# Causal scores of an attention stage: full tiles against late and early query tiles

## The chip, the cores and the metric

The kernel runs on one core of a Trainium2 chip. The metric is the device time of one execution in microseconds; the number for a kernel is the median of its runs. A profiled execution is one further run whose instructions were recorded; its span goes from the first to the last instruction of the core.

## The reference, cut to what matters

The whole is one transformer layer over x of shape (8, 128, 512): batch 8, 128 tokens, 512 features.

```
a = x @ cond_weight[adapter]                     # one 512x512 weight per batch element
q, k, v = a @ wq.T, a @ wk.T, a @ wv.T           # 32 query heads, 8 key/value heads, head size 16
q, k = rope(q), rope(k)
scores = q @ k.T / sqrt(16)                      # 4 query heads share a key head
masked = where(k_pos <= q_pos, scores, NEG)      # causal
attn = softmax(masked)                           # all 128 tokens lie within the allowed budgets
x = x + (attn @ v) @ wo.T
x = x + ffn(x @ W.T + b + lora(x))               # gated, 4-bit weights with scales, low-rank parts
```

With 128 tokens the top-chunk and budget masks of the attention allow every causal key, so the softmax is plain causal softmax. The kernel needs, for each head and query, the maximum over the causal keys, to subtract it ahead of the exponential.

## The kernel before, in words

The batch is split in two halves (i = 0, 1) of four batch elements, so a half has 512 tokens, one PSUM bank wide. A half passes through: adapter matmul, projection (six tiles t = 0..5: k, four query tiles, v), attention, output projection, second linear layer, feed-forward. Arrays are held with features on partitions and tokens along the row. Query tile j (0..3) holds for each of the 8 key heads g its query head j; partitions 0-63 hold key heads 0-3 and partitions 64-127 key heads 4-7 (r = 0, 1).

Matrix products keep accuracy by splitting a float32 value into a rounded high part and a rest. For the maxima alone, only the high parts are used: `sq` holds the rounded queries, `sk` the rounded keys four times, each time with the rows of other key heads set to zero (`k_masked`), so that one matmul of 64 rows gives four key heads side by side.

**Scores for the maxima** (`scores`, TensorE). For a batch b and a query tile j, two units r = 0, 1: the stationary operand is 128 queries of one tile, the moving one 4 x 128 keys, 512 columns, into one of three banks (`S_BANK`). A first matmul of the same shape adds the causal mask (`maskr`, two rank-64 factors), a second the scores. That makes eight units per batch. VectorE reduces each bank to 4 maxima per partition (`maxima`, L716) into `mx`. After eight, TensorE transposes `mx` (`turn_max`, L967), VectorE negates it into `shift` (`store_shift`, L727), and SP copies it by two DMAs (`load_shift`, L320) into row 3 of each 64-row half of `q4`. `ORDER` lists units and turns; `bank_read` makes a unit wait for the read of the unit three places ahead.

**Turned scores** (`scores_turned`, L983). With keys on partitions and queries of one key head along the row, 512 columns, one matmul takes the split key, the split query and the shift row together (`k4`, `q4`; 24 packing DMAs issued by SP, L296 to L305, fill their rows). ScalarE takes the exponential out of three banks (L488), POOL cuts the causal triangle (L626), TensorE multiplies by the values (`values`, L996) and by ones (`sums`, L1006), VectorE takes reciprocals (L736), POOL normalises (L609).

**Order.** Every engine runs a program written by hand. After the last projection tile TensorE issues the eight units of batch 0 with filler matmuls (`keep_warm`, L886) between, then the turn and four units of batch 1 (`FIRST` = 13 entries of `ORDER`). Loop b then alternates: two turned scores, two units, two turned scores, two units, values and sums of batch b-1, the turn, two turned scores, two units, two turned scores, two units, values and sums of batch b. VectorE reads in the same order, with the four reciprocals of b-1 in pairs between the last reads. A loop's first turned score waits for the shift row of its batch. On SP, the shift row of batch 0 is followed by eight adapter loads (each with a register load ahead of it), in half 0 also by two weight loads, and then by the shift rows of batches 1 to 3.

**Ahead of attention.** VectorE rotates tile after tile (`rotate`: two products and a shuffle, L692 to L701), POOL adds (`rope_sum`, L583) and later takes the rest of the split (`q_lo`, L589), ScalarE rounds (`q_hi`, L454). POOL's order is sum 0, sum 1, rest 0, sum 2, rest 1, sum 3, rest 2, rest 3.

## Time and profile before

| what | value |
|---|---|
| median of three runs | 402.25 us (400.89 to 404.22) |
| the profiled execution | 405.43 us, its span 402.6 us |
| mean granted TensorE clock | 0.961 of full |
| TensorE busy | 370.1 us, 92% of the span |
| VectorE busy | 235.7 us, 59% |
| ScalarE busy | 157.5 us, 39% |
| GpSimd (POOL) busy | 155.4 us, 39% |

The page gives the span in 40 equal slices, with a digit for each engine's busy tenths, the granted clock in tenths and the DMA rate; then groups of instructions by line with busy time, mean duration and the idle time in front of them with what ended it. The chain of waits follows the work that ended last back to the start. A timeline lists one engine's instructions in order of time, equal neighbours merged: start, duration, engine, line, operation, operands, count, and in brackets the idle time before and who released it. "PEld" is TensorE's weight load, "SPq" the queue on which SyncE issues DMAs.

### The profile page before, as it was taken

To read this page: it belongs to the slowest core of one execution; us is meant where nothing else is said; L and a number is where in the kernel's file an instruction comes from. 1 tells how busy PE (TensorE), PEld (TensorE's weight loads), DVE (VectorE), ACT (ScalarE), POOL (GpSimd) and SP (SyncE) were. 2 spreads that over 40 slices of the span, in tenths; PEclk is the share of its full clock that TensorE was granted. 3 is DMA by queue.
4 is the path that set the end of the run, shared out by engine and by line. 5 is a ranking of instruction groups with operands and counts; after the bars stand their busy time and mean duration, and the time that the engine had idled before them with its cause. 6 is when DMAs were issued, how large, how long until landed. Compare 5 with 4: busy or idle time off the path is not lost.

```text
span 402.6 us, 5121 instructions
## 1 busy us (share of the span) xinstructions
PE 370.1 (92%) x1856; PEld 260.0 (65%) x1856; DVE 235.7 (59%) x361; ACT 157.5 (39%) x274; POOL 155.4 (39%) x154
## 2 busy tenths in 40 slices
PE   6999987889989999999999997988899999999893
PEld 2988432223777888887899853422287788888682
DVE  0068685844635579995422777583531548999315
ACT  1256144442633267673002322445331326676200
POOL 6035953566760013324033372457765001424200
PEclk9899989988989999999999998896999999999999
DMA  7953731003213634345084272000502043433002
GB/s 224 409 184 129 264 88 69 3 1 106 87 55 126 241 104 147 115 131 211 0 240 180 78 285 70 15 2 3 209 22 84 0 156 118 145 112 124 0 0 105
DMA packets 21130, 46.72 MB, mean 116 GB/s; under 512 B 2674, under 2 KB 8690, under 8 KB 19826
## 3 DMA queue, kind: packets, MB, share of 16 engines
q1 hardware_dynamic: 18514, 45.28, 32.0%
q10 hardware_dynamic: 2592, 1.13, 1.1%
q8 instruction: 14, 0.23, 0.2%
q14 instruction: 10, 0.08, 0.1%
HBM read 36.31 MB, written 2.10 MB: 95 GB/s over the span
## 4 chain that ended last, share of the span: by engine, by line
PE 72%; DVE 9%; DMA 5%; POOL 5%; issue 3%; ACT 2%; SPq 2%; ACTq 1%; DVEq 0%; POOLq 0%
PE bank L1118 10%; PE bank L1117 10%; PE bank L879 6%; PE bank L880 5%; PE bank L881 5%; PE bank L1147 4%; PE bank L1148 4%; PE bank L1006 4%; PE bank L910 4%; DVE nrm L736 3%; PE bank L996 3%; DMA bias<-in_c_b_dram 3%; PE bank L1122 2%; PE bank L886 2%; PE bank L956 2%
## 5 line engine op out<-in xcount | busy, mean ns | idle before, releaser
L1117 PE MATMUL bank<-arena,wf 128*128 128x512 f32 x176 | 68.5, 389 | 0.0
L1118 PE MATMUL bank<-arena,wf 128*128 128x512 f32 x176 | 68.5, 389 | 0.0
L626 POOL TENSOR_SCALAR_AFFINE_SELECT slots<-slots 128x512 f32<-128x512 f32 x64 | 38.8, 635 | 41.2 <-ACT slots L488 41.1
L488 ACT ACTIVATE slots<-bank 128x512 f32<-128x512 f32 x64 | 33.7, 603 | 47.1 <-PE bank L983 47.0
L716 DVE TENSOR_REDUCE mx<-bank 128x4 f32<-128x512 f32 x64 | 41.0, 682 | 17.2 <-PE bank L960 16.6
L517 ACT ACTIVATE wf<-stage 128x512 fp32r<-128x512 int32 x32 | 20.1, 634 | 57.7 <-PE bank L1122 40.4
L646 POOL TENSOR_TENSOR xc<-slots,xc 128x512 fp32r<-128x512 f32 x8 | 11.0, 1375 | 78.7 <-ACT xc L534 78.7
L736 DVE RECIPROCAL nrm<-bank 128x128 f32<-128x128 f32 x32 | 28.1, 916 | 21.5 <-PE bank L1006 21.5
L1118 PEld LDWEIGHTS bank<-arena,wf 128*128 128x128 f32 x176 | 33.0, 188 | 6.9
L1117 PEld LDWEIGHTS bank<-arena,wf 128*128 128x128 f32 x176 | 33.0, 188 | 6.9
L836 DVE SCALAR_TENSOR_TENSOR slots<-slots 128x512 f32<-128x512 f32 x22 | 32.7, 1485 | 0.8
L646 POOL TENSOR_TENSOR arena<-slots,arena 128x512 fp32r<-128x512 f32 x14 | 19.9, 1424 | 29.6 <-ACT arena L534 29.6
L825 DVE TENSOR_SCALAR wf<-stage 128x512 fp32r<-128x512 int32 x34 | 17.3, 517 | 20.8 <-PE bank L1148 13.6
L983 PE MATMUL bank<-arena,k 64*128 64x512 f32 x64 | 23.5, 526 | 4.3 <-ACT slots L488 2.9
L956 PE MATMUL bank<-maskr 64*128 64x512 f32 x64 | 22.2, 487 | 3.6 <-DVE mx L716 3.4
L983 PEld LDWEIGHTS bank<-arena,k 64*128 64x128 f32 x64 | 10.1, 207 | 23.0 <-ACT slots L488 10.3
L1147 PE MATMUL bank<-arena,wf 128*128 128x512 f32 x56 | 22.2, 397 | 2.8 <-DVE wf L825 2.8
L1006 PE MATMUL bank<-slots,ones 128*32 128x512 f32 x128 | 20.0, 701 | 2.3 <-DVE nrm L736 2.3
L1148 PE MATMUL bank<-arena,wf 128*128 128x512 f32 x56 | 21.8, 390 | 0.0
L996 PE MATMUL bank<-slots,vpad 128*32 128x512 f32 x128 | 20.0, 697 | 2.0 <-POOL slots L626 2.0
L886 PE MATMUL bank<-warm 128*128 128x512 bf16 x64 | 19.5, 442 | 1.1 <-DVE warm L651 1.1
L848 DVE SCALAR_TENSOR_TENSOR slots<-bank,slots 128x512 f32<-128x512 f32 x22 | 15.2, 692 | 7.3 <-ACT slots L542 7.3
(137 smaller groups left out, 774.2 us busy)
## 6 DMA issues: line engine op xcount, KB each, us to landing
stage<-in_gu_q_dram SPq DMA_DIRECT2D x22, 512.0 KB, 3.8
stage<-in_dn_q_dram SPq DMA_DIRECT2D x10, 512.0 KB, 3.2
raw<-in_cond_w_dram SPq DMA_DIRECT2D x4, 1024.0 KB, 8.4
arena<-arena SPq DMA_DIRECT2D x16, 256.0 KB, 2.5
stage<-in_cond_w_dram SPq DMA_DIRECT2D x3, 1024.0 KB, 7.6
arena<-slots SPq DMA_DIRECT2D x8, 256.0 KB, 2.4
stage<-in_c_w_dram SPq DMA_DIRECT2D x2, 1024.0 KB, 4.8
out_dram<-slots SPq DMA_DIRECT2D x8, 256.0 KB, 4.9
```

Source lines behind the costliest of these rows:

```text
L488: nc.scalar.activation(slots[:, n, :], bank[ST_BANK[(8 * b + n) % 3]][:, :], ACT.Exp, scale=QK_SCALE).then_inc(s_exp, 1)
L626: nc.gpsimd.affine_select(out=p, in_=p, compare_op=ALU.is_ge, fill=0.0, base=0, pattern=[[0, GROUPS], [1, S]], channel_multiplier=-1).then ...
L716: nc.vector.tensor_reduce(mx[:, b % 2, 4 * t:4 * t + 4, j], bank[at][:, :].rearrange("p (g k) -> p g k", g=4), AX_X, ALU.max).then_inc(s_m ...
L736: nc.vector.reciprocal(nrm[:, b % 2, S * j:S * j + S], bank[1][:, S * j:S * j + S]).then_inc(s_rec, 1)
L836: nc.vector.scalar_tensor_tensor(out=u, in0=th, scalar=0.5, in1=u, op0=ALU.mult, op1=ALU.mult).then_inc(s_h, 1)
L983: mm(ps[:, :], k4[rows, g % 4, tokens], q4[rows, g % 4, :, tokens], start=True, stop=True).then_inc(s_ST, 1)
L996: last = mm(bank[0][32 * m:32 * m + 32, :], vpad[:, b, 2 * m + c, :], slots[:, ST_ORDER.index(2 * m + c), :], start=(c == 0), stop=(c == 1 ...
L1006: last = mm(bank[1][32 * m:32 * m + 32, :], ones2[:, c, :], slots[:, ST_ORDER.index(2 * m + c), :], start=(c == 0), stop=(c == 1), tile_po ...
L1117: mm(ps[w][:, :], wt[:, w, k, :], xb[:, 0, k, :], start=(k == 0), stop=False)
L1118: mm(ps[w][:, :], wt[:, w, k, :], xb[:, 1, k, :], start=False, stop=(k == KB - 1))
L1147: mm(bank[4 + o][:, :], wt, hid(n, 0), start=(n == 0), stop=False)
L1148: last = mm(bank[4 + o][:, :], wt, hid(n, 1), start=False, stop=(n == I_TILES - 1))
```

## The change

Per batch the eight units become six. **Late 0 and late 1** (each r = 0, 1): the stationary operand is queries 64 to 127 of two query tiles (2 x 64 = 128), the moving one all 4 x 128 keys; the mask is added on keys 64 to 127 only, 256 columns. **Early** (r = 0, 1): queries 0 to 63, keys 0 to 63 only; two score matmuls of 256 columns (tiles 0 and 1, tiles 2 and 3) share one bank, with one mask matmul of 512 columns. The stationary layout needs a copy `sp2` of the rounded queries, with the tiles interleaved by half tiles: four ScalarE copies per half (`q_pair`). The mask's query factor is held twice per part (`maskd`, 256 columns), its key factor in `maskr`. VectorE reduces a late bank to 4 and an early bank to 8 maxima per partition. The transposed maxima have another order, so the shift row is copied by four DMAs of half the size instead of two. On POOL the last rope sum moves ahead of the rest of tile 1. On TensorE the late 0 units of batch 0 are issued ahead of the last projection tile (v), and wait there for the copies of tiles 0 and 1; one group of filler matmuls between units falls away. In the loops the pair of units behind the second pair of turned scores falls away, and the reads on VectorE follow suit.

```diff
--- before.py
+++ after.py
...
-ORDER = [x for b in range(NB) for x in [("scores", 8 * b + n) for n in range(8)] + [("max", b)]]
-FIRST = 13
+PARTS = ("late 0", "late 1", "early")
+ORDER = [x for b in range(NB) for x in [(part, b, r) for part in PARTS for r in range(2)] + [("max", b, 0)]]
+FIRST = 11
...
-        maskr = sb("maskr", [P, 2, S], F32R)
+        maskr = sb("maskr", [P, 1, S], F32R)
+        maskd = sb("maskd", [P, 2, S], F32R)
...
-        mx = sb("mx", [P, 2, NKV, GROUPS], F32)
+        mx = sb("mx", [P, 2, 2, 2, PAIRS, 2], F32)
...
+        sp2 = arena[:, 2048:4096].rearrange("p (q b h j n) -> p q b h j n", q=2, b=NB, h=2, j=2)
...
-        maskf = slots_flat[:, 3584:3584 + 2 * S]
+        maskf = slots_flat[:, 3584:3584 + 3 * S]
...
         def f(ap):
...
+        def scores_to(n):
+            return len([x for x in ORDER[:n + 1] if x[0] != "max"])
...
         def wi(m):
...
                     for r in range(2):
...
-                        sp.dma_start(f(q4[row:row + 1, :, :, S * b:S * b + S]),
-                                     f(shift[4 * GROUPS * r:4 * GROUPS * r + 4 * GROUPS, b % 2, :])
-                                     ).then_inc(s_srow[b % 2], 16)
+                        for h in range(2):
+                            at = 16 * r + 8 * h
+                            sp.dma_start(f(q4[row:row + 1, :, :, S * b + 64 * h:S * b + 64 * h + 64]),
+                                         f(shift[at:at + 8, b % 2, :])).then_inc(s_srow[b % 2], 16)
...
                 def load_w2():
...
         def _(act):
             for b in range(1, NB):
...
-            for dst, src in ((keyrow[:, :], key_rows), (maskf[:, 0:S], mask_q), (maskf[:, S:2 * S], mask_k)):
+            for dst, src in ((keyrow[:, :], key_rows), (maskf[:, 0:2 * S], mask_q), (maskf[:, 2 * S:3 * S], mask_k)):
...
             def project_hi(k):
...
-            nc.scalar.activation(maskr[:, :, :].rearrange("p a n -> p (a n)"), maskf, ACT.Copy).then_inc(s_maskr, 1)
+            nc.scalar.activation(maskd[:, :, :].rearrange("p a n -> p (a n)"), maskf[:, 0:2 * S], ACT.Copy).then_inc(s_maskr, 1)
+            nc.scalar.activation(maskr[:, 0, :], maskf[:, 2 * S:3 * S], ACT.Copy).then_inc(s_maskr, 1)
...
             for dst, src in ((rope[:, :, :], rope_tab), (eyef[:, :], eye),
...
+                def q_pair(j):
+                    act.wait_ge(s_qhi, i * GROUPS + j + 1)
+                    nc.scalar.activation(sp2[:, j // 2, :, :, j % 2, :].rearrange("p b h n -> p (b h) n"),
+                                         f(sq[:, j, :]).rearrange("p (b n) -> p b n", b=2 * NB),
+                                         ACT.Copy).then_inc(s_qpair, 1)
...
                 for g in range(4):
...
-                for j in range(GROUPS):
-                    q_hi(j)
+                for jp in range(2):
+                    q_hi(2 * jp)
+                    q_hi(2 * jp + 1)
+                    q_pair(2 * jp)
+                    q_pair(2 * jp + 1)
...
                 rope_sum(1)
                 q_lo(0)
                 rope_sum(2)
+                rope_sum(3)
                 q_lo(1)
-                rope_sum(3)
                 q_lo(2)
                 q_lo(3)
                 if i == 0:
...
-                def maxima(s):
-
-                    b, j, t = s // 8, s % 8 // 2, s % 2
-                    at = S_BANK[ORDER.index(("scores", s)) % 3]
-                    dve.wait_ge(s_S, i * 32 + s + 1)
-                    nc.vector.tensor_reduce(mx[:, b % 2, 4 * t:4 * t + 4, j],
-                                            bank[at][:, :].rearrange("p (g k) -> p g k", g=4),
-                                            AX_X, ALU.max).then_inc(s_max, 1)
+                def maxima(n):
+                    part, b, r = ORDER[n]
+                    dve.wait_ge(s_S, i * 6 * NB + scores_to(n))
+                    ps = bank[S_BANK[n % 3]][:, :]
+                    if part == "early":
+                        to = mx[:, b % 2, r, 0, :, :].rearrange("p m j -> p j m")
+                        ps = ps.rearrange("p (j m k) -> p j m k", j=2, m=PAIRS)
+                    else:
+                        to = mx[:, b % 2, r, 1, :, PARTS.index(part)]
+                        ps = ps.rearrange("p (m k) -> p m k", m=PAIRS)
+                    nc.vector.tensor_reduce(to, ps, AX_X, ALU.max).then_inc(s_max, 1)
...
                 def store_shift(b):
...
-                    at = S_BANK[ORDER.index(("max", b)) % 3]
+                    at = S_BANK[ORDER.index(("max", b, 0)) % 3]
                     if b > 1:
-                        dve.wait_ge(s_srow[b % 2], 32 * (2 * i + b // 2))
+                        dve.wait_ge(s_srow[b % 2], 64 * (2 * i + b // 2))
                     elif i:
-                        dve.wait_ge(s_srow[b % 2], 32 * 2 * i)
+                        dve.wait_ge(s_srow[b % 2], 64 * 2 * i)
...
                 def read(n):
...
-                    kind, at = ORDER[n]
-                    (maxima if kind == "scores" else store_shift)(at)
+                    kind, b, _ = ORDER[n]
+                    if kind == "max":
+                        store_shift(b)
+                    else:
+                        maxima(n)
...
                 for n in range(FIRST):
...
                 for b in range(NB):
-                    read_next(2)
                     read_next(2)
                     read_next(1)
                     for at in (0, 2):
...
                 def bank_read(n):
...
                     if n >= 3:
-                        kind, at = ORDER[n - 3]
-                        if kind == "scores":
-                            pe.wait_ge(s_max, i * 32 + at + 1)
+                        kind, b, _ = ORDER[n - 3]
+                        if kind == "max":
+                            pe.wait_ge(s_shift, i * NB + b + 1)
                         else:
-                            pe.wait_ge(s_shift, i * NB + at + 1)
-
-                def scores(s):
-
-                    b, j = s // 8, s % 8 // 2
-                    n = ORDER.index(("scores", s))
+                            pe.wait_ge(s_max, i * 6 * NB + scores_to(n - 3))
+                def scores(n):
+                    part, b, _ = ORDER[n]
+                    early = part == "early"
                     if b == 0:
-                        pe.wait_ge(s_maskr, 1)
+                        pe.wait_ge(s_maskr, 2)
...
-                        pe.wait_ge(s_qhi, i * GROUPS + j + 1)
-                    tokens = slice(S * b, S * b + S)
-                    for r in range(2):
-                        rows = slice(64 * r, 64 * r + 64)
-                        bank_read(n + r)
-                        mm(bank[S_BANK[(n + r) % 3]][:, :], maskr[rows, 0, :], maskr[rows, 1:2, :].broadcast_to([64, GROUPS, S]),
-                           start=True, stop=False)
-                    for r in range(2):
-                        rows = slice(64 * r, 64 * r + 64)
-                        mm(bank[S_BANK[(n + r) % 3]][:, :], sq[rows, j, tokens], sk[rows, :, tokens],
-                           start=False, stop=True).then_inc(s_S, 1)
+                        pe.wait_ge(s_qpair, i * GROUPS + (4 if early else 2 * PARTS.index(part) + 2))
+                    ps = [bank[S_BANK[(n + r) % 3]][:, :] for r in range(2)]
+                    rows = [slice(64 * r, 64 * r + 64) for r in range(2)]
+                    if early:
+                        for r in range(2):
+                            bank_read(n + r)
+                            mm(ps[r], maskd[rows[r], 0, :], maskr[rows[r], 0:1, 0:64].broadcast_to([64, 8, 64]),
+                               start=True, stop=False)
+                        for jp in range(2):
+                            for r in range(2):
+                                last = mm(ps[r][:, 256 * jp:256 * jp + 256],
+                                          sp2[rows[r], jp, b, 0, :, :].rearrange("p j n -> p (j n)"),
+                                          sk[rows[r], :, S * b:S * b + 64], start=False, stop=(jp == 1))
+                                if jp == 1:
+                                    last.then_inc(s_S, 1)
+                    else:
+                        jp = PARTS.index(part)
+                        for r in range(2):
+                            bank_read(n + r)
+                            mm(ps[r], sp2[rows[r], jp, b, 1, :, :].rearrange("p j n -> p (j n)"),
+                               sk[rows[r], :, S * b:S * b + S], start=True, stop=False)
+                        for r in range(2):
+                            mm(ps[r].rearrange("p (m k) -> p m k", m=PAIRS)[:, :, 64:S], maskd[rows[r], 1, :],
+                               maskr[rows[r], 0:1, 64:S].broadcast_to([64, PAIRS, 64]),
+                               start=False, stop=True).then_inc(s_S, 1)
...
                 def turn_max(b):
-                    n = ORDER.index(("max", b))
+                    n = ORDER.index(("max", b, 0))
...
-                    pe.wait_ge(s_max, i * 32 + 8 * b + 8)
+                    pe.wait_ge(s_max, i * 6 * NB + 6 * b + 6)
...
-                                        mx[:, b % 2, :, :].rearrange("p g j -> p (g j)"),
+                                        mx[:, b % 2, :, :, :, :].rearrange("p r h m j -> p (r h m j)"),
...
                 def scores_turned(s):
...
                     if b == 0:
...
                     if s % 8 == 0:
-                        pe.wait_ge(s_srow[b % 2], 32 * (2 * i + b // 2 + 1))
+                        pe.wait_ge(s_srow[b % 2], 64 * (2 * i + b // 2 + 1))
                     if s >= 3:
...
+                def issue(n):
+                    kind, b, r = ORDER[n]
+                    if kind == "max":
+                        turn_max(b)
+                    elif r == 0:
+                        scores(n)
                 for t in range(2, PROJ):
+                    if t == PROJ - 1:
+                        issue(0)
                     for k in range(KB):
                         project(t, k)
...
-                for s in range(0, 8, 2):
-                    scores(s)
-                    if s < 6:
-                        keep_warm(WARM[3], 5)
+                issue(2)
+                keep_warm(WARM[3], 5)
+                issue(4)
...
-                def issue(n):
-                    kind, at = ORDER[n]
-                    if kind == "max":
-                        turn_max(at)
-                    elif at % 2 == 0:
-                        scores(at)
-
-                for n in range(8, FIRST):
+                for n in range(6, FIRST):
...
                     pair(b, 0)
...
                     pair(b, 1)
-                    issue_next(2)
                     if b:
...
+    mask_q = np.concatenate([mask_q[:, :64], mask_q[:, :64], mask_q[:, 64:], mask_q[:, 64:]], axis=1)
...
```

## Rows read from the trace of the kernel before

**Rows 1.** the page: span, granted clock, DMA rate (40 slices of the span)

```profile
span 402.6 us, 5121 instructions
...
PEclk9899989988989999999999998896999999999999
...
GB/s 224 409 184 129 264 88 69 3 1 106 87 55 126 241 104 147 115 131 211 0 240 180 78 285 70 15 2 3 209 22 84 0 156 118 145 112 124 0 0 105
```

**Rows 2.** timeline of PE: first turned scores, and the turned maxima of half 1

```profile
52.69 0.50 PE L983 MATMUL bank<-arena,k 64*128 64x512 f32 x2
...
63.34 0.50 PE L983 MATMUL bank<-arena,k 64*128 64x512 f32 x2 [1.29 <-DMA arena<-shift]
...
242.64 0.27 PE L967 MATMUL bank<-eyef,mx 128*32 128x128 f32 x1 [0.79 <-DVE mx L716]
...
246.83 0.79 PE L983 MATMUL bank<-arena,k 64*128 64x512 f32 x2
```

**Rows 3.** the chain of waits, half 0: start us, us, what

```profile
59.61 3.69 DMA arena<-shift
```

**Rows 4.** timeline of PE and of DVE, loop 1 of half 1

```profile
256.80 0.50 PE L983 MATMUL bank<-arena,k 64*128 64x512 f32 x2
...
257.99 1.05 PE L956 MATMUL bank<-maskr 64*128 64x512 f32 x2
...
259.20 1.06 PE L996 MATMUL bank<-slots,vpad 128*32 128x512 f32 x8
...
260.08 1.04 PE L1006 MATMUL bank<-slots,ones 128*32 128x512 f32 x8
...
267.19 0.50 PE L983 MATMUL bank<-arena,k 64*128 64x512 f32 x2
...
261.58 1.75 DVE L736 RECIPROCAL nrm<-bank 128x128 f32<-128x128 f32 x2
...
264.40 1.75 DVE L736 RECIPROCAL nrm<-bank 128x128 f32<-128x128 f32 x2
```

**Rows 5.** timeline of PE, end of loop 2 in half 1

```profile
275.41 1.68 PE L1006 MATMUL bank<-slots,ones 128*32 128x512 f32 x8 [0.25 <-DVE nrm L736]
```

**Rows 6.** the page's groups: busy us, mean ns, idle before

```profile
L716 DVE TENSOR_REDUCE mx<-bank 128x4 f32<-128x512 f32 x64 | 41.0, 682 | 17.2 <-PE bank L960 16.6
```

**Rows 7.** timelines of ACT, DVE, POOL and PE, entry of half 1

```profile
227.66 2.57 ACT L449 ACTIVATE wf<-khi,keyrow 128x512 fp32r<-128x512 f32 x4
...
232.08 0.63 ACT L454 ACTIVATE arena<-slots 128x512 fp32r<-128x512 f32 x1 [1.16 <-POOL slots L583]
...
234.27 0.74 DVE L701 STREAM_SHUFFLE slots<-nrm 128x512 f32<-128x512 f32 x1
...
235.77 1.27 POOL L583 TENSOR_TENSOR slots<-slots 128x512 f32<-128x512 f32 x1
...
235.58 0.61 PE L886 MATMUL bank<-warm 128*128 128x512 bf16 x2
```

**Rows 8.** timeline of SP's DMA issues, half 1

```profile
240.19 0.60 SPq L305 DMA_DIRECT2D arena<-slots  x1
...
243.26 1.22 SPq L320 DMA_DIRECT2D arena<-shift  x2
...
250.97 0.38 SPq L313 DMA_DIRECT2D loraB<-in_c_B_dram  x1
```

**Rows 9.** DMA issues: count, KB each, median us to landing

```profile
arena<-shift SPq DMA_DIRECT2D x16, 8.0 KB, 1.8
```

**Rows 10.** windows: each engine's busy us (count), PEclk, DMA share, GB/s

```profile
81.20:84.60 3.40, 3.40 (x19) 0.70 (x11) 0.70 (x1) 0.00 (x0) 1.65 (x3) 0.50 0.00 0
...
251.80:255.20 3.40, 3.40 (x16) 1.64 (x16) 2.11 (x5) 2.17 (x4) 2.44 (x4) 0.50 0.11 30
```

**Rows 11.** timeline of PE, values and sums of loop 2, half 0

```profile
80.65 1.49 PE L996 MATMUL bank<-slots,vpad 128*32 128x512 f32 x8 [0.66 <-POOL slots L626]
...
81.95 1.93 PE L1006 MATMUL bank<-slots,ones 128*32 128x512 f32 x8
```

More of the change, by code:

```diff
@@ L207, in adaln_attn_ffn @@
         s_qhi = sem("s_qhi")
+        s_qpair = sem("s_qpair")
         s_proj = sem("s_proj")
```

## The prediction

> **What bounds the kernel now.** I read the page first. The matmul engine is busy nearly all of the time, but that counts filler and pipelined overlap, so I went on to the chain of waits. It runs on the matmul engine through projection and feed-forward, where this change touches nothing. The stage it touches is attention, twice: from 43 us to about 96 us in half 0, and from 236 us to about 289 us in half 1. The clock line [rows 1] is below 9 tenths in several slices there.
>
> Inside a half, four batch loops follow each other. Loop b runs the turned scores of batch b and issues scores of b+1 and b+2, so the scores that the change rewrites stand in the entry (ahead of loop 0) and in loops 0, 1 and 2; loop 3 has none. A loop starts with the first L983 matmul of its batch. Three different things end these loops:
> - Loop 0 of half 0 waits for a DMA: the first L983 of batch 1, at 63.34, has 1.29 us of idle time ended by the copy of the shift row [rows 2]. That copy was issued at 59.61 and landed 3.69 us later [rows 3]; SP had been issuing adapter loads and 960 KB of weights before it.
> - Loop 1 goes through VectorE: reciprocals and maxima from 261.58 to 266.07, then the sums of its first half batch and the next loop's start at 267.19 [rows 4].
> - Loop 2 ends on a chain of exponentials and POOL selects, with VectorE 0.25 us behind it in half 1 [rows 5].
>
> **The change, part by part.** Removed: 2 of 8 maxima per batch, 16 of 64 at 682 ns, so 10.9 us of VectorE time [rows 6]; and 3/8 of the score columns (per row half 4096 become 2560). Added: four ScalarE copies per half of 0.64 us each (L449 takes 2.57 us for four of that shape [rows 7]); two more shift DMAs per batch, so SP issues for 2.45 us instead of 1.22 [rows 8]; and a wait of the matmul engine ahead of the V projection.
>
> *Start of the kernel.* One ScalarE copy is split in two, and the masks grow by 64 KB. ScalarE idles afterwards until the projection weights come, which hides the copy. The bytes go ahead of the small constants for which VectorE waits; at the 409 GB/s of that slice [rows 1] they are 0.16 us. Bounds 0 and 0.4; I take **+0.2**.
>
> *Entry, worked for half 1.* The second query tile is rounded from 232.08 to 232.71 [rows 7]; two copies later it is 233.9. The V projection would have begun at 232.86 (12 matmuls of 0.227 us before the filler at 235.58 [rows 7]). So the matmul engine stands 1.0 us. Queued behind are V, its transposes and filler; only ScalarE's copy of V waits for them, and it has slack. The first late scores take 0.6 us, and V ends at 237.2. The last rope sum no longer stands behind a subtraction on POOL: it follows the shuffle that ends at 235.0 instead of starting at 235.77 [rows 7], so the last rounding ends near 236.95 and its two copies near 238.05. Late 1 goes then, its two reads (0.65 us each) end near 240.05, the early pair is read by 241.4, and the maxima are turned at about 241.55 against 242.64 [rows 2]. But the same reorder delays the subtraction of tile 1, and with it the packing DMAs: SP is through with them near 241.9 instead of 240.8 [rows 8]. The shift row is then issued from 242.2 to 244.65, against 243.26 to 244.48 [rows 8]. The last of the four lands 1.8 us after its issue [rows 9], at 245.85; the first turned scores go at 245.9 instead of 246.83 [rows 2]. In half 0 the same working gives 52.75 against 52.69 [rows 2]: nothing.
>
> *Loop 0.* SP takes 6.87 us from the end of the shift issues (244.48) to the end of the adapter loads at 251.35 [rows 8], and nothing of that shrinks. Half 1: the loads end at 251.5, shift row 1 follows in four pieces, the last issued at 253.4 and landed at 255.2. The matmul engine, with the wait for two of the maxima gone, would be ready near 252.3, so the DMA decides: 255.2 instead of 256.80, **-1.6**. Half 0: SP's issues end 0.25 us later than before and the same 960 KB stand in front, so **+0.3**: the whole saving there is swallowed by the wait that exists already.
>
> *Loop 1.* Between the loop's start and the turned maxima stood two score units. The second ran from 257.99, waited for a maximum in between, and the values followed at 259.20 [rows 4]. It goes. Early scores end near +1.0 us from the loop's start, the second turned pair goes when the first exponential frees its bank at +1.2, the values at +1.5 instead of +2.4. So the reciprocals start 0.9 us earlier, and what follows them is as before (four reads, four reciprocals). **-0.9 in each half.** Cover: shift row 2 lands at about +7.9, due at +9.5. For the shorter late masks I give nothing, since a weight load of 0.18 us stands beside each matmul of 256 columns.
>
> *Loop 2.* Half 0: exponentials and selects set it, **0**. Half 1: the reciprocals come forward, and the 0.25 us [rows 5] go with 0.1 us beside them: **-0.35**.
>
> *The clock.* Each half now has a hole ahead of batch 1: from about 59.1 to 63.6 where there were 1.29 us, and from 252.3 to 255.2. In this trace the granted clock is 0.50 of 2.4 GHz, that is 1.2 GHz, in stretches behind such waiting: 81.2 to 84.6 after waits for exponentials, 251.8 to 255.2 after waits for maxima [rows 10]. Values and sums together took 1.49 and 1.93 us around 81 us [rows 11], against 1.06 and 1.04 at 259 [rows 4], so 1.3 us for one low stretch on the path. Bounds 0 and 1.3 per half; I take **+1.0 in each**, nearer the upper end because the holes are longer than the waits that stood before the stretches of rows 10. The Trainium skill (TensorE: Matmul & The Clock Gate, "HAM oscillation — how this bites in real kernels") says that a matmul engine kept waiting for DMA between short bursts comes back throttled each time. By that rule the sum would carry the upper end in both halves, 0.6 us more; the trace agrees in kind (PEclk 0.50 in rows 10).
>
> **Sum.** 0.2 + (0.3 - 0.9 + 1.0) + (-1.6 - 0.9 - 0.35 + 1.0) = **-1.25 us**. The profiled execution took 405.43 us and would take 404.2. It lay 3.2 us above the median of the runs; the same difference on the median of 402.25 gives **401.0 us**.
>
> **The rivals.**
> - *The clock stays up.* No low stretch meets loop 1, and the sum is -3.25: 399.0 us. For it: loops 1 and 2 of both halves have waits of up to 1.3 us now and run mostly at 2.4 GHz. Against it: the longer holes. Chance 0.25.
> - *Slower: the low clock spreads.* Place: loops 1 and 2 and the entry, where the matmul engine has fewer columns between the same waits, and a new 1.0 us wait ahead of V. Price: two low stretches on the path beyond the forecast's, -1.25 + 2 x 1.3 = +1.35, 403.6 us. From the first such stretch on, the gain is gone. For it: the clock falls in this stage already. Against it: filler and V stay as they are. Chance 0.17.
> - *The change does not do what it says.* If the values of loop 1 wait for POOL's selects rather than for the scores ahead of them, both terms of -0.9 vanish: 402.8 us. Those selects end ahead of the loop in this trace, so 0.08.
>
> **How the numbers follow.** Forecast 0.50; its own range is 399.5 to 402.5, from the clock's bounds and the start's. The range for 8 in 10 reaches to the clock-up case with half 0's wait up to 1.5 us shorter than worked out, 397.5, and to the spread case with the start's upper bound and one more late landing, 404.5. A measurement of this kernel tells about 1% (4 us) from no change. Faster than 398.2: half of the clock-up case and a little of the forecast, 0.20. Slower than 406.3: a part of the spread case, and what I have not seen, 0.10. Between: 0.70.
>
> **What would show the steps.** After: 48 maxima at about 0.68 us; 32 shift DMAs at 1.8 us; maxima of batch 0 turned some 1.1 us earlier after the projection; the first turned scores of batch 1 released by the shift DMA in both halves; loop 1 at about 9.5 us at full clock; low clock just behind the two holes. It would be wrong if loop 0 of half 1 had another releaser, if loop 1 stayed at 10.4 us at full clock, or if the query copies kept the matmul engine more than 1.5 us ahead of V.

## The result, and the profile after

The changed kernel takes 404.41 us (median of 20 runs, 402.24 to 406.18), the kernel before 402.25 us (median of 20, 398.05 to 404.86). The ratio is 1.0082, 95% interval 1.0059 to 1.0106: slower by 0.8%. The forecast was 401.0 us, faster by 1.25 us. The measured time is inside the range of 397.5 to 404.5, at its upper end, but the sign was wrong. Medians here and below are over all runs and ratios over the undisturbed ones alone, so the two can part: e2 has five disturbed runs of twelve, the profiled one among them, and a median of 403.55 us without them, and e7 has five of twelve and 398.06 us. Runs of the kernel before spread over 6 to 9 us in one set (one run at 411 us apart), and the sets were taken on different chips, so a difference between two experiments counts only when it is well above 1 us or when the traces show where it lies.

The two profiled executions have the same span, 402.6 us, by accident of the clock: outside attention, the one of before had a stretch at 1.2 GHz at 112 us, behind its first attention, that the one after had not. So the stage has to be read by itself: the filler behind the last loop starts at 98.01 us instead of 96.28 in half 0, and at 289.05 instead of 289.01 in half 1. The page of the changed kernel, span and granted clock:

```profile
span 402.6 us, 5070 instructions
...
PEclk8799959988999999999999997798899999999998
```

Counted from 0, slice 5 (half 0's entry and loop 0) holds a 5 where [rows 1] have an 8, and slices 24 and 25 (the same of half 1) a 7 each for an 8. The maxima, from the groups of instructions with their shapes kept apart:

```profile
L742 DVE TENSOR_REDUCE mx<-bank 128x4 f32<-128x512 f32 x32 | 20.3, 674 | 8.6 <-PE bank L999 8.6
...
L742 DVE TENSOR_REDUCE mx<-bank 128x8 f32<-128x512 f32 x16 | 10.3, 686 | 15.8 <-PE bank L987 15.8
```

48 maxima instead of 64, and one of eight values per partition costs what one of four did ([rows 6]: 682 ns). That is 10.4 us of VectorE time saved (10.9 had been worked out), and none of it arrived at the end. Where the time went shows first on SP. Of each half, these are its issues of the four shift DMAs of batch 0 and of the adapter load behind them:

```profile
50.38 3.11 SPq L330 DMA_DIRECT2D arena<-shift  x4
...
54.79 0.36 SPq L319 DMA_DIRECT2D loraA<-in_c_A_dram  x1
...
242.47 3.02 SPq L330 DMA_DIRECT2D arena<-shift  x4
...
247.18 0.36 SPq L319 DMA_DIRECT2D loraA<-in_c_A_dram  x1
```

In half 1 of the kernel before, the adapter load stood here:

```profile
245.26 0.37 SPq L311 DMA_DIRECT2D loraA<-in_c_A_dram  x1
```

Four issues take 3.02 to 3.11 us where two took 1.22 [rows 8], so 0.76 us each, not 0.61. The next adapter load goes 1.3 and 1.7 us behind them, where in half 1 of the kernel before it was 0.78 us (244.48 to 245.26). The first turned scores of batches 0 and 1 (L1023), with the values and sums ahead of batch 1 in half 1 (L1036, L1046), and in the last two rows the turned maxima of half 1 and the wait ahead of the V projection:

```profile
54.75 0.79 PE L1023 MATMUL bank<-arena,k 64*128 64x512 f32 x2 [1.62 <-DMA arena<-shift]
...
66.15 0.50 PE L1023 MATMUL bank<-arena,k 64*128 64x512 f32 x2 [2.67 <-DMA arena<-shift]
...
246.78 0.80 PE L1023 MATMUL bank<-arena,k 64*128 64x512 f32 x2 [1.73 <-DMA arena<-shift]
...
253.31 1.93 PE L1036 MATMUL bank<-slots,vpad 128*32 128x512 f32 x8
...
255.02 1.75 PE L1046 MATMUL bank<-slots,ones 128*32 128x512 f32 x8
...
256.93 0.50 PE L1023 MATMUL bank<-arena,k 64*128 64x512 f32 x2 [0.16 <-DMA arena<-shift]
...
241.86 0.27 PE L1007 MATMUL bank<-eyef,mx 128*32 128x128 f32 x1 [0.81 <-DVE mx L742]
...
234.02 0.50 PE L996 MATMUL bank<-wf,arena 64*128 64x512 f32 x2 [0.88 <-ACT arena L469]
```

All four first turned scores here are released by the shift DMA; of the kernel before it was one ([rows 2] and [rows 4] have the others without a wait). In half 0, batch 1 starts at 66.15 instead of 63.34. 0.83 us of that stem from the start of the kernel (the projection began at 26.67 instead of 25.84), 1.23 from the entry, 0.75 from loop 0. In half 1, batch 1 starts at 256.93 against 256.80 [rows 4], where 255.2 had been forecast. But there the matmul engine waited for the row for 0.16 us only: its values and sums, 1.93 and 1.75 us against 1.06 and 1.04 in the rows of loop 1 at full clock [rows 4], kept it busy until 256.77. So two things ended that loop nearly together, the row and a matmul engine at the low clock. The windows of the loops of half 0 (1, 2) and half 1 (0, 1, 2), with the busy time of PE, PEld, DVE, ACT, POOL, then the clock, the DMA share and GB/s:

```profile
66.10:75.70 9.60, 7.80 (x55) 2.96 (x55) 7.05 (x11) 4.73 (x9) 4.79 (x8) 1.00 0.02 3
75.70:86.00 10.30, 9.05 (x51) 2.90 (x47) 5.00 (x8) 5.13 (x10) 7.27 (x10) 0.83 0.01 3
246.70:256.90 10.20, 9.21 (x39) 4.36 (x39) 4.14 (x7) 4.32 (x8) 4.83 (x8) 0.52 0.19 54
256.90:266.50 9.60, 7.83 (x55) 2.95 (x55) 7.07 (x11) 4.73 (x9) 4.79 (x8) 1.00 0.02 3
266.50:277.00 10.50, 9.25 (x53) 2.99 (x49) 4.98 (x8) 5.13 (x10) 7.27 (x10) 0.84 0.01 2
```

Loop 1 takes 9.6 us in both halves at full clock instead of 10.4: the one gain of the forecast that reached the end of its loop. Loop 2 takes 10.3 and 10.5 us with a clock of 0.83 of full, and loop 0 of half 1 runs almost wholly at 1.2 GHz.

### The profile page after: what moved, and what is told of

It is laid out like the page before. It is cut to its first block, busy times and chain, and to the rows that moved or that the text cites. A ratio compares the mean times of both kernels' runs of the same rounds, so it can differ in the third digit from the quotient of the medians.

```text
span 402.6 us, 5070 instructions
## 1 busy us (share of the span) xinstructions
PE 362.3 (90%) x1828; PEld 259.1 (64%) x1828; DVE 225.1 (56%) x345; ACT 161.8 (40%) x283; POOL 155.5 (39%) x154
## 4 chain that ended last, share of the span: by engine, by line
PE 66%; DVE 8%; POOL 6%; SPq 6%; DMA 5%; issue 3%; ACT 3%; ACTq 1%; DVEq 0%
PE bank L1157 10%; PE bank L1158 10%; PE bank L905 5%; PE bank L907 5%; PE bank L906 5%; PE bank L1187 4%; PE bank L1188 4%; PE bank L1046 4%; PE bank L1036 4%; PE bank L936 4%; DMA bias<-in_c_b_dram 3%; DVE nrm L760 3%; SPq L330 3%; PE bank L1162 2%; DMA slots<-in_mask_k_dram 2%
## 5 line engine op out<-in xcount | busy, mean ns | idle before, releaser
L742 DVE TENSOR_REDUCE mx<-bank 128x4 f32<-128x512 f32 (+1 forms) x48 | 30.6, 678 | 24.4 <-PE bank L987 15.8
L1023 PE MATMUL bank<-arena,k 64*128 64x512 f32 x64 | 25.7, 543 | 10.1 <-DMA arena<-shift 6.2
L1023 PEld LDWEIGHTS bank<-arena,k 64*128 64x128 f32 x64 | 10.8, 211 | 28.4 <-issue 12.0
L1036 PE MATMUL bank<-slots,vpad 128*32 128x512 f32 x128 | 21.6, 752 | 2.7 <-POOL slots L646 2.7
L1046 PE MATMUL bank<-slots,ones 128*32 128x512 f32 x128 | 20.6, 720 | 1.3 <-DVE nrm L760 1.3
L905 PE MATMUL bank<-xc,projw 128*128 128x512 f32 x48 | 19.1, 398 | 0.3 <-DVE xc L700 0.3
L907 PE MATMUL bank<-xc,projw 128*128 128x512 f32 x48 | 18.7, 390 | 0.0
```

The costliest lines, as they stand in the source:

```text
L905: mm(ps, whi, xhi, start=start, stop=False)
L907: return mm(ps, wlo, xhi, start=False, stop=stop)
L1023: mm(ps[:, :], k4[rows, g % 4, tokens], q4[rows, g % 4, :, tokens], start=True, stop=True).then_inc(s_ST, 1)
L1036: last = mm(bank[0][32 * m:32 * m + 32, :], vpad[:, b, 2 * m + c, :], slots[:, ST_ORDER.index(2 * m + c), :], start=(c == 0), stop=(c == 1 ...
L1046: last = mm(bank[1][32 * m:32 * m + 32, :], ones2[:, c, :], slots[:, ST_ORDER.index(2 * m + c), :], start=(c == 0), stop=(c == 1), tile_po ...
```

## The experiments

**The theories.** A: the two more shift DMAs per batch, issued by SP ahead of the adapter loads, lengthen the entry and loop 0 in both halves. B: fewer columns on the matmul engine between the same waits lower the granted clock. C: the wait ahead of V costs the entry. D: the packing DMAs, later by the new order on POOL, cost it. Every kernel was timed beside the kernel before on the same chip; "clock" is the mean over its timed runs, where the kernel before had 0.967 to 0.972.

| run | scores | median us | ratio to before, 95% | clock |
|---|---|---|---|---|
| after | new | 404.41 | 1.0082 (1.0059 to 1.0106) | 0.948 |
| e2 four shift DMAs | old | 407.11 | 1.0067 (1.0024 to 1.0111) | 0.957 |
| e3 V first | new | 404.23 | 1.0067 (1.0039 to 1.0096) | 0.947 |
| e4 POOL's old order | new | 405.05 | 1.0083 (1.0047 to 1.0120) | 0.951 |
| e5 rows on two queues | new | 403.54 | 1.0055 (1.0003 to 1.0106) | 0.948 |
| e6 rows first | new | 401.91 | 1.0044 (0.9996 to 1.0091) | 0.948 |
| e7 rows first | old | 400.25 | 0.9918 (0.9862 to 0.9974) | 0.967 |
| e8 rows first, two queues | new | 402.35 | 1.0056 (1.0013 to 1.0099) | 0.949 |
| e10 rows first, columns filled | new | 399.37 | 0.9969 (0.9930 to 1.0008) | 0.967 |
| e11 e8, columns filled | new | 400.36 | 0.9993 (0.9956 to 1.0030) | 0.962 |
| e12 rows first, fewer columns | old | 400.31 | 0.9989 (0.9952 to 1.0025) | 0.956 |
| e13 columns filled | new | 404.02 | 1.0090 (1.0054 to 1.0127) | 0.958 |
| e14 e10, more filler at entry | new | 398.14 | 0.9939 (0.9902 to 0.9976) | 0.974 |
| e15 e7, more filler at entry | old | 399.69 | 0.9961 (0.9924 to 0.9998) | 0.973 |
| e16 half the rows copied | new | 401.64 | 1.0019 (0.9984 to 1.0053) | 0.955 |

**e2: the kernel before with four shift DMAs.**

```diff
-                        sp.dma_start(f(q4[row:row + 1, :, :, tokens of b]), f(shift[16 * r:16 * r + 16, b % 2, :]))
+                        for h in range(2):
+                            at = 16 * r + 8 * h
+                            sp.dma_start(f(q4[row:row + 1, 2 * h:2 * h + 2, :, tokens of b]), f(shift[at:at + 8, b % 2, :]))
```

> The kernel before, with each shift row copied by four DMAs of half the size (split by key heads, pieces of 512 bytes), nothing else changed. Theory A: two more issues of 0.6 us per batch on SP delay batch 0 of half 0 and batch 1 of both halves, +1.2 us or so where a loop waits for the row (half 0), less where it has slack (half 1), together 1.5 to 2.5 us more than before. Theory B: below 0.5 us.

Measured: 1.0067, about as much slower as the whole change (2.7 us by the ratio, 1.5 to 2.5 expected). SP's issues (start, duration), and then the first turned scores of batches 0 and 1 of half 0, of this kernel:

```profile
50.09 2.90 SPq L322 DMA_DIRECT2D arena<-shift  x4
...
54.30 0.36 SPq L311 DMA_DIRECT2D loraA<-in_c_A_dram  x1
...
54.25 0.50 PE L984 MATMUL bank<-arena,k 64*128 64x512 f32 x2 [1.37 <-DMA arena<-shift]
...
65.63 0.55 PE L984 MATMUL bank<-arena,k 64*128 64x512 f32 x2 [1.95 <-DMA arena<-shift]
```

The old scores with four DMAs have the entry and the loop 0 of the changed kernel (54.25 and 65.63; after: 54.75 and 66.15). Theory A holds for the old scores. An issue costs 0.72 us here, with pieces of 512 bytes.

**e16: the changed kernel with only half of each shift row.** Two DMAs for the whole row can't stand for the four as they are, since the row's order needs a pattern of four dimensions, so the late half is left out.

```diff
-                        for h in range(2):
+                        for h in range(1):      # and 32 instead of 64 in the waits for s_srow
```

> The kernel after with only two of the four shift DMAs of each batch; the maxima of the late queries are not copied, which leaves out part of the computation. Everything else as in after. Theory A: entry and loop 0 lose the 1.8 us of added issue each, and it takes 2.5 to 4 us less than after, 400.5 to 402. Theory B: less than 1 us less, at the low clock of after (0.948).

Measured: 1.0019 and 401.64 us, against 1.0082 and 404.41: 2.5 to 2.8 us of the change's cost are two more DMAs per batch. SP's issues and the first turned scores of batch 1 in half 1:

```profile
243.16 1.58 SPq L330 DMA_DIRECT2D arena<-shift  x2
...
246.04 0.36 SPq L319 DMA_DIRECT2D loraA<-in_c_A_dram  x1
...
254.91 0.50 PE L1023 MATMUL bank<-arena,k 64*128 64x512 f32 x2 [0.59 <-DMA arena<-shift]
```

254.91, against 256.93 after and the forecast's 255.2. Two such issues take 1.58 us, 0.8 each, so it is not their number that makes one dear. The next adapter load goes 1.30 us behind them, so the longer gap does not need four issues either. What makes both longer, the traces don't part: pieces are smaller (256 bytes), and there are fewer partitions to an issue. The clock stays low (0.955), and the kernel can't be told from the one before (0.9984 to 1.0053), where the forecast had it faster by 0.3%: theory A explains the loss, but not why no gain is left.

**e3 and e4: the entry's order.** e3 puts the late 0 units behind the V projection, e4 gives POOL its old order of sums and rests.

```diff
 e3                 for t in range(2, PROJ):
-                    if t == PROJ - 1:
-                        issue(0)
...
                 keep_warm(WARM[2], 5)
+                issue(0)
+                keep_warm(WARM[3], 5)
                 issue(2)
 e4                 rope_sum(2)
-                rope_sum(3)
                 q_lo(1)
+                rope_sum(3)
                 q_lo(2)
```

> The kernel after, but the value projection runs ahead of all score units again, as before; the late 0 units follow it, with one more group of filler. Theory A holds that the entry is bound by the packing DMAs and the shift row's issues on SP, so that this order matters little: within 0.7 us of after. Theory C (the wait of the matmul engine for the query copies ahead of V costs the entry): 1 us per half less than after, 402.5 us.

> The kernel after, with POOL's order of rope sums and rests as before. Theory D (the later rest of tile 1 delays the packing DMAs, which stand ahead of the shift row on SP): SP ends packing about 0.6 to 1.3 us earlier, but the last rope sum, the last query copies and the maxima come about 0.7 us later, so the two cancel: within 0.7 us of after. If packing is what decides, it is up to 2 us faster than after.

1.0067 and 1.0083: neither differs from after, as expected under theory A. Theories C and D fall: no gain from either order.

**e6 and e7: rows of batch 1 first.** Both kernels with SP issuing the shift row of batch 1 directly behind that of batch 0.

```diff
                 load_shift(0)
-                load_lora()
+                load_shift(1)
                 if i:
-                    for b in range(1, NB):
+                    load_lora()
+                    for b in range(2, NB):
                         load_shift(b)
...
                         if r == 0:
-                            for b in range(1, NB):
+                            load_lora()
+                            for b in range(2, NB):
                                 load_shift(b)
```

> The kernel after, with SP issuing the shift row of batch 1 directly after that of batch 0, ahead of the adapter loads and (half 0) ahead of the two weight loads. Theory A: loop 0 loses its wait for the DMA in half 1 and most of it in half 0: it ends near 8 us after its start at 1.2 GHz instead of 10.2 and 11.4, so 4 to 5 us less than after, 399.5 to 400.5. Theory B: the hole closes but the clock stays low there, less than 2 us gained.

> The kernel before, with the same order on SP as in e6. In half 0 loop 0 waited 1.3 us for its row, in half 1 it had no wait. Theory A: 1 to 1.5 us less than before, about 401, and the comparison with e6 gives the worth of the changed scores once SP is out of the way: the changed scores then win by about 1 to 2 us. Theory B: no difference between the two orders, and e6 stays slower than e7.

e6 takes 401.91 us, 2.5 less than after, where 4 to 5 had been expected; e7 takes 400.25 us, ratio 0.9918, clearly faster than before and by more than the 1 to 1.5 us expected. So the order on SP is worth something with either scores. The comparison of the two went against the expectation: with the urgent row first, the new scores are not 1 to 2 us faster than the old ones but slower, by 1.3% by the ratios and 0.4% (1.7 us) by the medians. Windows of loops 0, 1 and 2 of half 0, new scores (e6):

```profile
52.10:61.20 9.10, 7.93 (x39) 3.70 (x39) 4.14 (x7) 4.22 (x8) 4.79 (x8) 0.62 0.19 67
61.20:70.80 9.60, 7.86 (x59) 2.96 (x55) 6.82 (x11) 4.73 (x9) 4.79 (x8) 1.00 0.31 101
70.80:81.20 10.40, 9.15 (x51) 2.96 (x47) 5.24 (x8) 5.13 (x10) 7.27 (x10) 0.85 0.01 2
```

and old scores (e7):

```profile
52.50:62.50 10.00, 8.46 (x39) 4.04 (x41) 6.03 (x11) 4.35 (x8) 4.84 (x8) 0.72 0.21 75
62.50:72.80 10.30, 8.71 (x61) 3.13 (x57) 7.76 (x12) 4.73 (x9) 4.79 (x8) 1.00 0.28 80
72.80:82.00 9.20, 7.77 (x53) 2.56 (x49) 6.88 (x11) 5.13 (x10) 6.74 (x10) 1.00 0.01 2
```

Loop 0 and loop 1 are shorter with the new scores, 9.1 and 9.6 against 10.0 and 10.3. Loop 2 takes it back: 10.4 us at 0.85 against 9.2 us at 1.00. And the clock over all timed runs is 0.948 against 0.967. That is what theory B says, and the next runs test it.

**e10, e12, e13: the number of columns.** e10 is e6 with every opening matmul issued twice (4096 columns per batch and row half, as before the change); e12 is e7 with the mask on 128 of 512 columns (2560, as after); e13 is after with e10's edit.

```diff
 e10, e13 (late units; the early mask likewise)
                             bank_read(n + r)
-                            mm(ps[r], sp2[...], sk[...], start=True, stop=False)
+                            for stop in (True, False):
+                                mm(ps[r], sp2[...], sk[...], start=True, stop=stop)
 e12
-                        mm(bank[...][:, :], maskr[rows, 0, :], maskr[rows, 1:2, :].broadcast_to([64, GROUPS, S]), start=True, stop=False)
+                        mm(bank[...][:, :], sq[rows, j, tokens], sk[rows, :, tokens], start=True, stop=False)
...
-                        mm(bank[...][:, :], sq[rows, j, tokens], sk[rows, :, tokens], start=False, stop=True).then_inc(s_S, 1)
+                        mm(bank[...][:, 0:S], maskr[rows, 0, :], maskr[rows, 1, :], start=False, stop=True).then_inc(s_S, 1)
```

> e6 (new scores, rows of batch 1 first) with every opening matmul of 512 columns of a score unit issued twice, the first time as a group of its own, so that the matmul engine streams 4096 columns per batch and row half again, as before the change; its results are the same. In the timed runs so far every kernel with the new scores had a mean granted clock of 0.947 to 0.951, every one with the old scores 0.957 to 0.968, whatever SP did. Theory B (the missing columns lower the clock): the clock returns to 0.96 or more, the low stretch in loop 2 (loop 10.3 us instead of 9.2) becomes rarer, and the kernel takes 1 to 2.5 us less than e6 although it does more. Theory A alone (only SP's issues cost): no gain, or 0.3 us slower than e6 by the added work.

> e7 (old scores, rows first) with the causal mask added on 128 of the 512 columns of each unit only, so the maxima of the other three key heads run over all keys; this leaves out part of the mask. The matmul engine then streams 2560 columns per batch and row half, as in the changed kernel, with everything else as in e7. Theory B: the mean clock falls from 0.967 to 0.95 and the time rises by 1 to 3 us over e7 although work was taken away. Without it: the same time as e7 or up to 0.5 us less, and the same clock.

> The kernel after, SP's order unchanged, with the opening matmul of every score unit issued twice as in e10. It parts the two causes. Theory B says the columns cost 1.5 to 2.5 us in the changed kernel: clock back to 0.96 or more, 402 to 403 us. If SP's issues alone explain the slowdown (theory A), it stays at 404.4 or above.

e10: more work, 399.37 us instead of 401.91, clock 0.967 instead of 0.948. e12: less work, ratio 0.9989 instead of 0.9918 and clock 0.956 instead of 0.967, though its median (400.31) is that of e7 (400.25) and the two intervals overlap. The columns move the clock in both directions. That they move the time is supported by e10 (2.5 us by the medians, 0.75% by the ratios, with intervals that overlap by 0.1%) and by e11 against e8 below (2.0 us), and only suggested by e12. e10 also issues more matmuls than e6; e12 has as many as e7, each of the masks being shorter, so for the clock at least the number of matmuls is not what matters. Loop 2 of e10, half 0:

```profile
73.20:82.00 8.80, 7.55 (x53) 2.87 (x49) 5.19 (x8) 5.13 (x10) 6.71 (x10) 1.00 0.01 2
```

8.8 us at full clock. Of the loops 2 with the new scores that the profiles show whole, ten of eleven with 2560 columns took 10.1 to 11.1 us (the other 9.1), and three of five with 4096 took 8.8 (the others 9.8 and 10.7). But for e13 theory B missed: with SP's order as in the changed kernel, the filled columns bring the clock to 0.958 and no time (1.0090). So in the changed kernel itself no cost in time of the missing columns is shown. Loop 1 of both halves in e13's profile shows what can happen there:

```profile
65.60:77.80 12.20, 10.81 (x61) 4.36 (x61) 6.83 (x11) 4.83 (x9) 4.84 (x8) 0.73 0.01 3
261.10:270.70 9.60, 8.19 (x61) 3.64 (x61) 6.85 (x11) 4.73 (x9) 4.80 (x8) 1.00 0.01 2
```

In half 0 batch 1 had waited 3.90 us for its row, the low clock came with it, and the loop took 12.2 us instead of 9.6. This is the case that the prediction had priced at 1.0 us; here it cost 2.6. The profiled run took 407.25 us, 3 above e13's median, so it is not the usual one.

**e5, e8, e11: the rows on two queues.** Half of each row is issued by ScalarE, between its fourth and fifth exponential of the loop ahead, and for batch 0 ahead of the loops.

```diff
                     for n in range(NKV):
+                        if b < NB - 1 and n == EVACUATE_AT:
+                            act_shift(b + 1)      # waits s_shift, two dma_starts of r = 1; SP keeps r = 0
```

> The kernel after, with two of the four shift DMAs of each batch issued by ScalarE's queue (row half 64 to 127) and two by SP. Theory A (SP's issues of four shift DMAs and what stands behind them bound entry and loop 0): SP issues 1.3 us instead of 3.0 per batch, the first turned scores of batch 0 come 1.2 us or more earlier, those of batch 1 about 2 us earlier in half 1 and 1.5 in half 0, and the kernel takes 2 to 3.5 us less than after, 401 to 402.5. Theory B (the low clock costs it): within 1 us of 404.4.

> The kernel after with both e5 and e6: rows of batch 1 first, and issued from two queues. Theory A: the entry's 1.2 us per half comes on top of e6, so about 398. Theory B: near e6 or worse, since ScalarE now spends 1.3 us of issue between exponentials in each loop.

> The same on e8 (rows first and from two queues). Theory B: clock 0.96 or more, 398.5 to 400 us. Otherwise like e8, 402.4.

e5 has 1.0055 and 403.54 us, e8 1.0056 against e6's 1.0044, e11 0.9993 against e10's 0.9969. The gains that theory A gave e5 and e8 did not come: both lie where theory B had them. e11 has the clock expected (0.962) and 400.36 us, just above its range. Taking issues off SP by giving them to ScalarE brings nothing measurable over the orders of after and e6. The first turned scores of batches 0 and 1 in half 1 of e5 show one reason:

```profile
245.36 0.79 PE L1033 MATMUL bank<-arena,k 64*128 64x512 f32 x2 [0.16 <-DMA arena<-shift]
...
255.45 0.50 PE L1033 MATMUL bank<-arena,k 64*128 64x512 f32 x2
```

Batch 1 does not wait for its row any more, and the loop still takes 10.1 us, at a granted clock of 0.54 of full: with the row in time, the slow matmul engine ends it.

**e14 and e15: more filler in the wait for the first row.** `WARM[4]` from 4 to 7, on e10 and on e7.

> e10 with seven instead of four filler matmuls ahead of the first turned scores of a half, where the matmul engine waited 0.5 to 1.3 us for the shift row. Theory B: the low stretches of loop 0 become rarer, 0 to 1 us less than e10, about 399. If filler on the path costs more than the clock gives back, up to 1 us more.

> The kernel before (old scores) with rows of batch 1 first on SP and seven instead of four filler matmuls ahead of the first turned scores: the partner of e14. If the new scores are worth something once SP's order and the clock are taken care of, e15 lies 1 us or more above e14 (398.1), at 399.5 to 400.5. If they are worth nothing, e15 is at 398 or below.

e14 has the lowest median of the study, 398.14 us, ratio 0.9939 (0.9902 to 0.9976), and is faster than both kernels of the case. By the ratio e7 (0.9918) is no slower: the two intervals overlap. Span and clock of its page, and loop 0 of either half:

```profile
span 395.0 us, 5178 instructions
...
PEclk9899999998999999999999999999899999999998
...
53.70:61.00 7.30, 6.16 (x45) 3.50 (x45) 4.14 (x7) 4.13 (x8) 4.79 (x8) 1.00 0.01 2
...
242.80:250.50 7.70, 6.47 (x45) 3.48 (x45) 4.14 (x7) 4.13 (x8) 4.79 (x8) 1.00 0.02 5
```

Loop 0 is 7.3 and 7.7 us at full clock, against 10.65 and 10.0 before and 11.4 and 10.2 after. e15, the same with the old scores, has 399.69 us and 0.9961 (0.9924 to 0.9998); e7 without the filler had 0.9918, so with the old scores no gain from the filler is shown. The intervals of e14 and e15 overlap, so whether the new scores, with 16 maxima fewer, are worth anything in the end stays open: the ratios differ by 0.9 us and the medians by 1.5, in their favour.

## Why the prediction was wrong

- **The term of SP's issues was mis-sized, and it turned no difference into a loss.** The text had two more shift DMAs at 0.61 us each, 2.45 us for four; four took 3.02 to 3.11. It took the 6.87 us from their end to the end of the adapter loads as fixed; it was 7.23 in half 1 and 7.35 in half 0. In half 1, 255.2 was forecast for batch 1 and 256.93 came, so the -1.6 us of loop 0 were not there: that difference alone is more than the forecast gain. In half 0 it was 1.2 us at the entry (forecast 0.06) and 0.75 in loop 0 (forecast 0.3 for both). e16 and e2 show the cause. Without two of the four DMAs (e16) the kernel can't be told from the one before, so this term alone does not bring the forecast gain back.
- **The matmul engine in loop 0.** That loop 0 would end by the DMA in both halves was right, but in half 1 by 0.16 us. The text had the matmul engine ready near 252.3, 6.4 us after the loop's forecast start, and put the clock's cost behind this point. The engine was ready at 256.77, 10.0 us after the start, at 0.52 of full clock in this loop. In e14 the same loop took 7.7 us at full clock, and in e5, with the row in time, 10.1 us at 0.54. So a row in time would not have given the -1.6 us at that clock.
- **The entry.** Maxima of half 1 turned at 241.86 instead of 242.64, 0.8 us earlier (forecast 1.1). The wait ahead of V was 0.88 us (forecast 1.0), and e3 shows no gain from taking it away. But the first turned scores went at 246.78, no earlier than before (forecast 245.9): the issues began at 242.47 instead of 242.2 and took 0.6 us more than worked out.
- **Loop 1** gained 0.8 us in each half (forecast 0.9). Right, and the only gain that reached the end of its loop.
- **Loop 2** was called 0 and -0.35 with a duration set by exponentials and selects. It is 9.2 us at full clock (e7), and the 10.1 of before held a stretch at 1.2 GHz. With the new scores it is 10.3 to 10.5, so +0.2 and +0.6 us in the profile after.
- **The clock** was priced at 1.0 us per half, put into loop 1 behind the hole. The direction was right, the place wrong in this profile: the low clock lies in loop 0 and in loop 2, loop 1 ran at full clock in both halves, and e13 shows the case as it was drawn. The rival "the low clock spreads" (403.6 us, from fewer columns between the same waits) came nearest of all. Fewer columns between the same waits is what e6 against e10 shows for the clock and for loop 2, though e13 shows no cost of it in the changed kernel; it deserved more than 0.17. The Trainium skill (TensorE: Matmul & The Clock Gate, "HAM oscillation — how this bites in real kernels") has the matmul engine throttled again by every wait for DMA between short bursts of work. Loop 1 of half 0 agrees in e13, with 0.73 of full clock behind a wait of 3.90 us, and not in the profile after, with 1.00 behind one of 2.67 us; the low stretches of loop 2 lie where exponentials and selects are waited for.
- **The start** (+0.2) can't be judged: the projection began 0.83 us later in the profile after, but the profiles with the larger masks lie on both sides of the kernel before (e6 by 24.90, e13 at 26.44, the kernel before at 25.84).
- **The chances.** "Within 1%" had 0.70, and that is what came. But the sum set a small gain against a cost whose two bounds had been written for its clock and not for its issues. The price of a DMA issue of another shape was taken as the old one, without a bound.

## What to carry to other kernels

When a change swaps compute for more small DMAs on a queue that issues in order, price the issue itself, bound it from above by more than the old shape's duration, and look at everything that stands behind it on that queue; moving the one urgent row ahead of eight adapter loads that are not urgent (e7) gained about as much as the change lost. When work is taken from a matmul engine that waits anyhow, look at what the granted clock does: here work that does nothing gave time back once the row came first (e10, e11), and none where it did not (e13). Where a stage holds low stretches in the one profile at hand, its durations are not those of its chain at full clock: price the stage at either clock, and ask which comes last in each case.

## What the runs showed of the hardware that was not expected

- One shift DMA kept SP for 0.50 to 0.60 us with 16 partitions in one pattern, mostly for 0.63 us (the first of a group 0.80) with 8 partitions and pieces of 512 bytes (e2), and mostly for 0.68 us (the first 0.79 to 0.89) with 8 partitions and pieces of 256 bytes (after), while the last one of batch 1 in half 1 of after still landed 1.82 us after its issue began. Why is open.
- The mean granted clock went with the columns per batch more than with anything else changed: every kernel with 2560 columns had 0.947 to 0.956, every one with 4096 had 0.957 to 0.974. Within a group the waits show: e2 (0.957), e13 (0.958) and e11 (0.962) are the lowest with 4096, e16 (0.955) is near the top with 2560, and the two with more filler in a wait (e14 and e15, 0.974 and 0.973) are the highest of all.
- A maximum over 512 columns takes 686 ns for eight results and 674 for four.
